# Routing of units 0 to 6 of the second mixer: from VectorE to GpSimd

### What does this kernel compute?

```python
x = x + _L1_conv_ref(_ln_c(x), ...)          # convolution, gates, scan over chunks of 16 tokens, norm, projection
t = _to_tokens(x)
t = t + _L1_ffn_ref(_ln_t(t), ...)

def _L1_ffn_ref(x, gate_w, gate_b, w1, b1, w2, b2):
    scores = jnp.einsum('bsd,de->bse', x, gate_w) + gate_b
    probs = jax.nn.softmax(scores, axis=-1)
    topk_vals, topk_idx = jax.lax.top_k(probs, 2)
    mask = jnp.sum(jax.nn.one_hot(topk_idx, 4), axis=-2)
    masked = probs * mask
    masked = masked / (jnp.sum(masked, axis=-1, keepdims=True) + 1e-09)
    h = gelu(jnp.einsum('bsd,edh->ebsh', x, w1) + b1[:, None, None, :])
    y = jnp.einsum('ebsh,ehd->ebsd', h, w2) + b2[:, None, None, :]
    return jnp.einsum('bse,ebsd->bsd', masked, y)
```

### What does the change do?

In steps 32+16u to 43+16u of units 0 to 6, GpSimd now does the parts 0 and 5 to 11. VectorE keeps the row sums, part 4 (scores, maximum, distances) and the piece of part 8 that reads the ranks from PSUM. Operations are rewritten where GpSimd's program needs it: a fused operation becomes two, a reduction over four experts becomes additions, comparisons of two tensors become a difference and a comparison with 0, and the reciprocal becomes a square and a power of -0.5. The row sums get two buffers in the arena. Semaphores are added between the engines (row_sums_set, and waits on var and gates in VectorE), and GpSimd waits once for mix_in. Unit 7 is routed as before.

```diff
@@ -318,11 +318,11 @@
         free_w2 = w2[:, :, :].rearrange("p a b -> p (a b)")
         of_unit = {}
         taken = 0
-        for name, n in (("sums", 6), ("mom", 5), ("gs", NEXP), ("gd", NEXP), ("ge", NEXP), ("sel", NEXP), ("gn", NEXP), ("gm", NEXP), ("beats", NPAIR), ("loses", 2), ("both", 2),
+        for name, n in (("mom", 5), ("gs", NEXP), ("gd", NEXP), ("ge", NEXP), ("sel", NEXP), ("gn", NEXP), ("gm", NEXP), ("beats", NPAIR), ("loses", 2), ("both", 2),
                         ("gcol", 5), ("chosen", NPAIR), ("ranks", NPAIR), ("slot_f", 1), ("slot", UNITS)):
             of_unit[name] = free_w2[:, taken:taken + n * UNIT].rearrange("p (a b) -> p a b", b=UNIT)
             taken += n * UNIT
-        of_unit["sums"] = of_unit["sums"].rearrange("p a b -> p (a b)").rearrange("p (a b) -> p a b", b=6)
+        of_unit["sums"] = part(2, UNIT, 6)
         of_unit["slot"] = of_unit["slot"].bitcast(U32)
         carry_before = stats[:, SIDE - 1, :]
         carry1, ends1 = (free_w2[:, taken + n * NPAIR:taken + (n + 1) * NPAIR] for n in range(2))
@@ -332,6 +332,7 @@
         ssm_in = sem("ssm_in")
         x_first = [sem(f"x_first{n}") for n in range(FIRST_PARTS - 1)]
         dve_chain, pool_chain, a_exp_ready = sem("dve_chain"), sem("pool_chain"), sem("a_exp_ready")
+        row_sums_set, pool_route_chain = sem("row_sums_set"), sem("pool_route_chain")
         series_chain, norm_chain, route_chain = sem("series_chain"), sem("norm_chain"), sem("route_chain")
         ones_set, prep_pe, prep_done = sem("ones_set"), sem("prep_pe"), sem("prep_done")
         stage_end, waited = sem("stage_end"), sem("waited")
@@ -763,6 +764,7 @@
             ch.link(pool.memset(xbc[:, :, :, CONV:XB], 0.0))
             pool.memset(rest[D:D + 2, :, :].bitcast(F32), 1.0).then_inc(ones_set, 1)
             pool.wait_ge(ones_set, 2)
+            pool.wait_ge(mix_in, 16 * 8)
 
             def steps_from(g, c, i):
 
@@ -783,6 +785,92 @@
                     pool.wait_ge(s["ex"], g * NQ + (i // Q + 1))
                 pool.tensor_tensor(st1[:, :, :], st[:, :, :],
                                    ex3[:, i // Q % 2, 2, i % Q, :].unsqueeze(2).to_broadcast([P, NH, HD]), ALU.mult).then_inc(s["s1"], 1)
+
+            ch_route = Chain(pool, pool_route_chain)
+
+            def route_unit(u, n):
+                t = of_unit
+                mine = rows_of_unit(u)
+                mo, gcol, picked, ranks, sums = t["mom"], t["gcol"], t["chosen"], t["ranks"], t["sums"][:, u % 2]
+                over_e = lambda a: a.unsqueeze(1).to_broadcast([P, NEXP, UNIT])
+                do, link = ch_route.done, ch_route.link
+                ch_route.wait()
+                if n == 0:
+                    pool.wait_ge(row_sums_set, u + 1)
+                    do(pool.tensor_tensor(mo[:, 0, :], sums[:, :, 1], sums[:, :, 4], ALU.add))
+                    do(pool.tensor_tensor(mo[:, 1, :], sums[:, :, 1], sums[:, :, 4], ALU.subtract))
+                    link(pool.tensor_tensor(mo[:, 2, :], sums[:, :, 2], sums[:, :, 5], ALU.add))
+                    do(pool.tensor_scalar(mine[:, :, COL_MEAN], mo[:, 0, :], 0.5, None, ALU.mult))
+                    link(pool.tensor_tensor(mo[:, 1, :], mo[:, 1, :], mo[:, 1, :], ALU.mult))
+                    link(pool.tensor_scalar(mo[:, 3, :], mo[:, 1, :], D / 4.0, None, ALU.mult))
+                    link(pool.tensor_tensor(mo[:, 3, :], mo[:, 3, :], mo[:, 2, :], ALU.add))
+                    pool.tensor_scalar(mo[:, 4, :], mo[:, 3, :], 1.0 / D, 1e-5, ALU.mult, ALU.add).then_inc(rt["var"], 1)
+                elif n == 5:
+                    pool.wait_ge(rt["dist"], G + u + 1)
+                    for first, a in ((0, 0), (3, 1), (5, 2)):
+                        k = NEXP - 1 - a
+                        do(pool.tensor_tensor(t["beats"][:, first:first + k, :], t["gd"][:, a, :].unsqueeze(1).to_broadcast([P, k, UNIT]), t["gd"][:, a + 1:NEXP, :], ALU.subtract))
+                    ch_route.wait()
+                    link(pool.tensor_scalar(t["beats"], t["beats"], 0.0, None, ALU.is_ge))
+                    do(pool.tensor_tensor(t["sel"][:, 2:4, :], t["beats"][:, 1:3, :], t["beats"][:, 3:5, :], ALU.add))
+                    do(pool.tensor_tensor(t["sel"][:, 0, :], t["beats"][:, 0, :], t["beats"][:, 1, :], ALU.add))
+                    do(pool.tensor_tensor(t["sel"][:, 1, :], t["beats"][:, 3, :], t["beats"][:, 4, :], ALU.add))
+                elif n == 6:
+                    do(pool.tensor_tensor(t["sel"][:, 0, :], t["sel"][:, 0, :], t["beats"][:, 2, :], ALU.add))
+                    do(pool.tensor_tensor(t["sel"][:, 1, :], t["sel"][:, 1, :], t["beats"][:, 0, :], ALU.subtract))
+                    do(pool.tensor_tensor(t["sel"][:, 2, :], t["sel"][:, 2, :], t["beats"][:, 5, :], ALU.subtract))
+                    link(pool.tensor_tensor(t["sel"][:, 3, :], t["sel"][:, 3, :], t["beats"][:, 5, :], ALU.add))
+                    do(pool.tensor_scalar(t["sel"][:, 0, :], t["sel"][:, 0, :], 2.0, None, ALU.is_ge))
+                    do(pool.tensor_scalar(t["sel"][:, 1, :], t["sel"][:, 1, :], 1.0, None, ALU.is_ge))
+                    do(pool.tensor_scalar(t["sel"][:, 2, :], t["sel"][:, 2, :], 0.0, None, ALU.is_le))
+                    link(pool.tensor_scalar(t["sel"][:, 3, :], t["sel"][:, 3, :], 1.0, None, ALU.is_le))
+                    if u:
+                        pool.wait_ge(rt["rank_read"], u)
+                    for first, a in ((0, 0), (3, 1), (5, 2)):
+                        k = NEXP - 1 - a
+                        i = pool.tensor_tensor(picked[:, first:first + k, :], t["sel"][:, a + 1:NEXP, :], t["sel"][:, a, :].unsqueeze(1).to_broadcast([P, k, UNIT]), ALU.mult)
+                        if a < 2:
+                            do(i)
+                    ch_route.wait()
+                    i.then_inc(rt["chosen"], 1)
+                elif n == 7:
+                    pool.wait_ge(rt["exp"], G + u + 1)
+                    do(pool.tensor_tensor(t["loses"], t["ge"][:, 0:2, :], t["ge"][:, 2:4, :], ALU.add))
+                    link(pool.tensor_tensor(t["gn"], t["sel"], t["ge"], ALU.mult))
+                    do(pool.tensor_tensor(t["both"], t["gn"][:, 0:2, :], t["gn"][:, 2:4, :], ALU.add))
+                    do(pool.tensor_tensor(gcol[:, 1, :], t["loses"][:, 0, :], t["loses"][:, 1, :], ALU.add))
+                elif n == 8:
+                    do(pool.tensor_scalar(gcol[:, 1, :], gcol[:, 1, :], 1e-9, None, ALU.mult))
+                    link(pool.tensor_tensor(gcol[:, 2, :], t["both"][:, 0, :], t["both"][:, 1, :], ALU.add))
+                    link(pool.tensor_tensor(gcol[:, 3, :], gcol[:, 1, :], gcol[:, 2, :], ALU.add))
+                    link(pool.tensor_tensor(gcol[:, 3, :], gcol[:, 3, :], gcol[:, 3, :], ALU.mult))
+                    link(pool.tensor_tensor(gcol[:, 0, :], gcol[:, 3, :], half_neg[:, 0:UNIT], ALU.pow))
+                    do(pool.tensor_tensor(t["gm"], t["gn"], over_e(gcol[:, 0, :]), ALU.mult))
+                    if u == UNITS - LATE_UNITS:
+                        do(pool.tensor_copy(carry_before, carry1))
+                elif n == 9:
+                    pool.wait_ge(rt["rank_read"], u + 1)
+                    pool.wait_ge(rt["chosen"], G + u + 1)
+                    link(pool.tensor_tensor(ranks, ranks, carry1.unsqueeze(2).to_broadcast([P, NPAIR, UNIT]), ALU.add))
+                    do(pool.tensor_tensor(carry1, carry1, ends1, ALU.add))
+                    do(pool.tensor_tensor(ranks, ranks, picked, ALU.mult))
+                    do(pool.tensor_tensor(gcol[:, 1, :], picked[:, 3, :], picked[:, 4, :], ALU.add))
+                    do(pool.tensor_tensor(gcol[:, 2, :], picked[:, 1, :], picked[:, 3, :], ALU.add))
+                    do(pool.tensor_tensor(gcol[:, 3, :], picked[:, 5, :], t["gm"][:, 2, :], ALU.mult))
+                    do(pool.tensor_tensor(gcol[:, 4, :], picked[:, 0, :], t["gm"][:, 1, :], ALU.mult))
+                elif n == 10:
+                    do(pool.tensor_tensor(gcol[:, 1, :], gcol[:, 1, :], t["gm"][:, 1, :], ALU.mult))
+                    do(pool.tensor_tensor(gcol[:, 2, :], gcol[:, 2, :], t["gm"][:, 2, :], ALU.mult))
+                    link(pool.tensor_tensor(ranks[:, 0:3, :], ranks[:, 0:3, :], ranks[:, 3:6, :], ALU.add))
+                    do(pool.tensor_tensor(gcol[:, 1, :], gcol[:, 1, :], gcol[:, 3, :], ALU.add))
+                    do(pool.tensor_tensor(gcol[:, 2, :], gcol[:, 2, :], gcol[:, 4, :], ALU.add))
+                    link(pool.tensor_tensor(t["slot_f"][:, 0, :], ranks[:, 0, :], ranks[:, 1, :], ALU.add))
+                    link(pool.tensor_tensor(t["slot_f"][:, 0, :], t["slot_f"][:, 0, :], ranks[:, 2, :], ALU.add))
+                    pool.tensor_copy(t["slot"][:, u, :], t["slot_f"][:, 0, :]).then_inc(rt["slots"], 1)
+                elif n == 11:
+                    do(pool.tensor_tensor(mine[:, :, COL_GA], gcol[:, 1, :], t["gm"][:, 0, :], ALU.add))
```

(28 more changed lines are left out.)

### What did one profiled run look like?

The page is one execution under the profiler, slowest core; times in us unless marked ns, Lnnn a source line. Parts: engine busy times, 40 slices in busy tenths (PEclk is TensorE's granted clock), DMA queues, the critical chain, the costliest instruction groups (busy, mean ns, idle before and its releaser), DMA issues. The chain is left out here.

```text
span 2003.9 us, 65487 instructions
## 1 busy us (share of the span) xinstructions
PE 1779.9 (89%) x25822; PEld 1421.9 (71%) x25822; DVE 1609.0 (80%) x5181; ACT 1110.8 (55%) x2203; POOL 1259.5 (63%) x1313
## 2 busy tenths in 40 slices
PE   4877958999999489999999999999999959999996
PEld 3665755777777378878777777777878646777775
DVE  6688788987778567889898897988898778777774
ACT  3344316777777455555555555555544236777774
POOL 3248656877787545444575656566665657777776
PEclk9677678999999789999999999999999669999998
DMA  9320023667555630000000000000000035655653
GB/s 145 106 78 30 30 70 128 193 215 225 178 184 187 138 52 3 4 3 3 8 11 8 12 10 11 9 12 11 12 11 12 13 128 163 205 187 182 193 185 123
DMA packets 95413, 174.31 MB, mean 87 GB/s; under 512 B 53256, under 2 KB 66550, under 8 KB 95108
## 3 DMA queue, kind: packets, MB, share of 16 engines
q10 hardware_dynamic: 21312, 102.00, 15.9%
q1 hardware_dynamic: 56516, 41.86, 9.0%
q0 software_dynamic: 17280, 26.26, 3.8%
HBM read 134.71 MB, written 36.72 MB: 86 GB/s over the span
## 5 line engine op out<-in xcount | busy, mean ns | idle before, releaser
L1178 PE MATMUL ps<-rounded 97*128 97x512 f32 (+4 forms) x952 | 388.8, 408 | 19.9 <-DMA rounded<-weights_by_expert 7.7
L1179 PE MATMUL ps<-rounded 97*128 97x512 f32 (+4 forms) x952 | 370.0, 389 | 0.0
L1180 PE MATMUL ps<-rounded 97*128 97x512 f32 (+4 forms) x952 | 369.7, 388 | 0.0
L953 ACT ACTIVATE rounded<-ps 128x512 fp32r<-128x512 f32 (+1 forms) x444 | 259.8, 585 | 193.1 <-PE ps L1180 121.9
L1270 PE MATMUL ps<-rounded 128*128 128x224 f32 (+1 forms) x2256 | 349.6, 297 | 3.3 <-DVE arena L1391 3.3
L2101 DVE TENSOR_TENSOR rounded<-arena,rounded 128x512 fp32r<-128x512 f32 (+1 forms) x321 | 251.0, 785 | 113.8 <-ACT arena L954 112.2
L1270 PEld LDWEIGHTS ps<-rounded 128*128 128x128 f32 x2256 | 304.2, 198 | 37.1 <-issue 4.9
L954 ACT ACTIVATE arena<-ps 128x512 f32<-128x512 f32 (+1 forms) x444 | 260.3, 586 | 0.0
L772 POOL TENSOR_TENSOR w<-arena,consts 128x384 f32<-128x384 f32 x128 | 107.4, 840 | 219.1 <-DVE arena L1475 219.1
L1178 PEld LDWEIGHTS ps<-rounded 97*128 97x128 f32 (+2 forms) x952 | 167.9, 176 | 76.6 <-issue 13.9
L704 POOL TENSOR_TENSOR rounded<-arena,rounded 128x512 fp32r<-128x512 f32 (+1 forms) x123 | 154.7, 1258 | 79.3 <-ACT arena L954 76.6
(11 more groups left out here) (361 smaller groups left out, 3890.3 us busy)
## 6 DMA issues: line engine op xcount, KB each, us to landing
rounded<-weights_by_expert ACTq DMA_DIRECT2D x148, 673.0 KB
arena<-rows SPq DMA_DIRECT2D x68, 208.0 KB, 3.1
residual<-in_x SPq DMA_DIRECT2D x16, 384.0 KB, 7.4
weights_by_expert<-rounded SPq DMA_DIRECT2D x8, 672.0 KB, 3.5
residual<-after_ffn SPq DMA_DIRECT2D x12, 384.0 KB, 7.5
w<-in_w SPq DMA_DIRECT2D x4, 576.0 KB
rows<-arena SPq DMA_DIRECT2D x11, 208.0 KB, 3.2
after_ffn<-arena POOLq DMA_INDIRECT x142
```

Of the source, the lines that this page charges most:

```text
L953: act.activation(hidr[:, 0, c, 0:width(t)], bank(UPS[step % len(UPS)])[:, 0:width(t)], ACT.Gelu)
L1178: pe.matmul(dst, left[0], right[0], start=start, stop=False)
L1179: pe.matmul(dst, left[1], right[0], start=False, stop=False)
L1180: return pe.matmul(dst, left[0], right[1], start=False, stop=stop)
```

### How fast was the old version?

| | us |
|---|---|
| time, median of 3 runs | 2146.17 (2134.62 to 2146.44) |
| span of the profiled execution | 2003.9 |
| TensorE busy in it | 1779.9 (89%) |
| VectorE busy | 1609.0 (80%) |
| ScalarE busy | 1110.8 (55%) |
| GpSimd busy | 1259.5 (63%) |

### What was expected?

The prediction took VectorE to set the pace at least part of the time where the change acts. Units give 45 us, the mixer's end costs about 5 us: 2146 - 40 = 2106 us, range 2076 to 2146.

### What happened to the run time?

New time over old: 1.0141, so slower.

The kernel became slower: 2156.86 us (median of 7 runs, 2151.04 to 2158.64) against 2137.05 us before (7 runs, 2129.04 to 2146.44), a ratio of 1.0141 with a 95% interval of 1.0107 to 1.0176. Every run after is longer than every run before.

The account below looks back on a forecast made before the run.

Parts of the forecast that it names:

- the delay by bursts: Mixer with routing: GpSimd's bursts delay the decayed state now and then, holding up VectorE; about half of 13 us a unit kept.
- 5 us at the end: End of the mixer, where short steps meet the serial chain on GpSimd: a cost of about 5 us.
- The idle time of 122 us in 500: GpSimd's wait for VectorE's time steps, taken to leave room for 17 to 20 us of routing a unit.
- The strongest way to the other side: GpSimd's bursts set the pace, traffic holds up VectorE: unit 3 us longer, end 10 us, about 2175 us; slower by over 1%: 0.12.
- The relief of VectorE: Units with routing: about 17 us a unit leaves VectorE, 13 us a unit possible, about half kept: 45 us over six to seven units.
- 113 x 2128 / 2412 = 100: A unit with routing, 113 us, would take about 100 us if TensorE alone set the pace.
- Held-up operations: VectorE's routing: much of 17 us a unit is operations held up 0.8 to 2.2 us on average, others of their size 0.16.

### Why was the prediction wrong?

The forecast was 2106 us, 40 us below the 2146 us known then; the kernel took 2156.86 us against 2137.05 us before in more runs, slower by a ratio of 1.0141.

**Main cause.** GpSimd runs its program in order, and the change put the new routing behind GpSimd's wait for the time steps of a group of four rows and in front of work that other engines need soon: the decayed state, the scaled inputs and the token norm. In parts 8 and 9 of unit 2 GpSimd stands idle for 7.6 us before the time steps, and then does 6.3 us of routing, 2.93 us of it one power of 16 columns, before the token norm is out. ScalarE stands idle for 4.5 us until that norm comes, VectorE behind it for 5.9 us, and TensorE then for 3.2 us. In 600 us ScalarE waits for the token norm for 32.9 us (before: not at all), and TensorE waits for VectorE for 21.1 us, up to 3.4 us at a time (before: 11.9 us, up to 1.8 us). With the same operations moved ahead of the wait, and nothing else changed, the kernel took 0.9924 of the time before (0.9876 to 0.9972) instead of 1.0141, ScalarE's wait for the token norm fell to 0.3 us, TensorE's waits for VectorE to 8.0 us, and the step of part 9 from 13.7 us to 8.6 us. The place alone is worth 2.2%, some 46 us (1.6 to 2.8% by the intervals; 1.9% by the medians). The Trainium skill, PSUM — Partial Sum Buffer, section Engine vs sequencer instructions, states that the queues of ScalarE, VectorE and GpSimd are "strict FIFO". The trace agrees, with GpSimd idle for 7.6 us while part 8, whose data were there, stood behind the waiting instruction; moved ahead of it, part 8 began 10.4 us before the time steps came.

**The step that failed: the delay by bursts.** The prediction said that bursts on GpSimd would delay the decayed state "now and then", and took off about half the gain and 5 us at the end for all costs. It compared sums: 70 us busy a unit, 17 to 20 us more, room in 100 us. These sums were about right: GpSimd's routing took 16 us a unit, and once routing ran GpSimd was 63 to 70% busy. What decides is where the idle time lies in the program and where the new work does. The idle time of 122 us in 500 that the prediction read as room ends at one instruction in each group of four rows, and the diff placed the call behind that instruction. The delay then comes in every unit. With the rows of a unit as steps, part 8 in step 8 and part 9 in step 9, step 9 grew by 8.1 us (13.7 against 5.6) and step 8 shrank by 3.3 us. Steps 12 to 15, in which GpSimd routes nothing, grew by 3.7 us as well, and with the parts ahead of the wait they were back at 27.9 us; what makes them longer stays open. With the power alone made a multiplication, the kernel took 1.0031 of before (0.9974 to 1.0089), 23 us less than with it (9 to 37 us by the intervals), where 7 x 2.7 = 19 us were shortened: within this noise, what stands behind the wait counts in full.

**The strongest way to the other side** was named in the prediction: bursts in program order ahead of the next decayed state, together with traffic that holds up VectorE for more than is taken away, 2175 us, and a chance of 0.12 for slower by over 1%. Its first half happened, at 2157 us; its chance was too low. Its second half did not: VectorE's busy time fell from 499 to 421 us in 600. The longest waits for GpSimd were not for the decayed state (VectorE, 19.7 us in 600) but for the two norms that ScalarE applies: the token norm (32.9 us) and the norm of the scan's output (47.4 us).

**The relief of VectorE: right in kind, half in size.** The prediction let a unit fall from 113 us towards 100, and credited 45 us of relief in all. With the parts ahead of the wait and, besides, the removed operations put back on VectorE as dead copies, the kernel took 1.0032 of before (0.9989 to 1.0075); with the parts ahead of the wait alone 0.9924. So the relief is worth 1.1%, 23 us (9 to 37 us by the intervals).

One term of the sum was read too large. 113 x 2128 / 2412 = 100 (a unit's length times TensorE's instructions in 100 us with and without routing) takes every TensorE instruction that is missing for room that VectorE's relief gives back. But in the stretch with routing, 1100 to 1200 us of the first trace, TensorE was busy for 93.3%, so only 6.7% of it, some 7.5 us a unit, was idle; most of the rest goes with its granted clock of 0.95. The relief did not bring the clock back: over 950 to 1550 us it was 0.93 in a second trace of the kernel before and 0.93 with the parts ahead of the wait, while TensorE's idle time fell from 34 to 24 us, and a unit from 118.8 to 116.5 us. This is read from single executions, and no run held the clock fixed.

```profile
950.00:1550.00 600.00, 576.45 (x12658) 469.78 (x12656) 456.59 (x1764) 306.41 (x600) 421.27 (x711) 0.93 0.03 9
```

This window is of the kernel with the parts ahead of the wait; the first number after the length is TensorE's busy time, and 0.93 the granted clock. The trace that the prediction was read from was also of a quick execution (2003.9 us, VectorE 89% busy and a clock of 0.97 over 600 us), while the second trace of the same kernel (2132.6 us, nearer to the timed runs) has 83% and 0.93.

Another reason is likely but was not tested: TensorE had work queued while VectorE was held up. Steps 0 and 1 of unit 2, before (second trace) and after, in windows:

```profile
1206.60:1214.60 8.00, 6.81 (x148) 5.50 (x147) 7.86 (x24) 3.01 (x6) 5.45 (x7) 1.00 0.02 9
1214.60:1220.10 5.50, 5.45 (x147) 4.58 (x147) 3.85 (x13) 5.00 (x11) 5.42 (x8) 1.00 0.02 4
```

```profile
1210.50:1215.00 4.50, 4.50 (x140) 4.14 (x138) 4.43 (x19) 1.12 (x3) 2.09 (x7) 1.00 0.01 2
1215.00:1224.80 9.80, 9.80 (x187) 7.97 (x182) 3.90 (x13) 6.43 (x13) 9.28 (x15) 1.00 0.03 9
```

The first number after the length is TensorE. Step 0 shrinks from 8.0 to 4.5 us when the held-up operations leave VectorE, and step 1 grows from 5.5 to 9.8 us, with TensorE busy in all of it and VectorE in 3.9 us. The boundary between steps moved; the sum is 13.5 before and 14.3 after. In accord with this, the kernel with only parts 0, 5 and 6 on GpSimd, behind the wait, took 0.9992 of before (0.9945 to 1.0040): nothing gained.

**Held-up operations.** The prediction read the long means of some VectorE operations (a 128x16 operation at 2.18 us on average where others take 0.16) as waits that the change removes. They do go, but that hold-up was worth less than its length, as the relief shows. In the first trace of before one such 128x16 operation runs from 1122.04 to 1124.94 us, and GpSimd's 128x768 product from 1123.40 to 1124.90 us: the two end together. With the operations put back on VectorE such lengths are back too (up to 2.34 us for a 128x96 sum). The Trainium skill, GPSIMD Engine Reference, section 1, Specifications, says that GpSimd's SBUF interfaces are "Shared with VectorE" and names VectorE instructions with two SBUF inputs among those that contend. The long operations meant here have two SBUF inputs, so the traces are in accord, though no run here took GpSimd's traffic away to prove it. Two inputs are not the whole of it: a 128x48 operation with one input also took up to 1.85 us (0.16 us at least).

**The clock.** Behind a stall of TensorE of 3.2 us in unit 2 the granted clock was 0.50, the 1.2 GHz level, for 8 us. Over 950 to 1550 us it was 0.91 after the change, 0.93 in the second trace before and 0.93 with the parts ahead of the wait. TensorE's idle time in those 600 us was 42 us after, 34 us before and 24 us with the parts ahead of the wait (600 less its busy time). So the clock probably adds to the loss, but no experiment parts it from the stalls. A low clock is also not the mark of the bad place: with the parts ahead of the wait it was 0.63 over 1234 to 1248 us, where TensorE was busy for 13.04 of 14 us.

**The account.** In parts of the time before: relief of VectorE -1.1%, GpSimd's routing in a good place +0.3%, its place behind the wait +2.2%, together +1.4%. The three come to the measured change by construction, since they are the differences along one chain of kernels (0.9924 from 1.0032, 1.0032 from 1, 1.0141 from 0.9924); their sum proves nothing, and each is uncertain by 0.4 to 0.65%. The relief was measured with the routing in the good place only. With the gates' operations left out as well as the parts moved ahead, the kernel took 0.9849 (0.9801 to 0.9897); as its interval overlaps that of 0.9924, what those operations still cost stays open.

How much of the 2.2% goes through the token norm, the norm of the scan's output or the decayed state was not tried one by one, but the traces narrow it. Over 950 to 1550 us ScalarE waited for the token norm for 32.9 us after the change (1.0141 of before), 12.5 us with the power made a multiplication (1.0031), 9.3 us with parts 7 to 11 back on VectorE (0.9992) and 0.3 us with the parts ahead of the wait (0.9924). VectorE's wait for the decayed state falls in the same order: 19.7, 6.3, 4.7 us and none. The wait for the norm of the scan's output was 47.4, 50.2, 42.3 and 31.0 us: it stays long in kernels that lost nothing clear, so it is the least likely of the three. Whether the routing would do as well behind the token norm as ahead of the wait was not tried.

### What carries over to other kernels?

Before work is moved to an engine with idle time, find the instruction that ends its idle time, and put the work ahead of it if its inputs are there. Here the same operations behind that instruction made the kernel slower (1.0141), and ahead of it faster (0.9924), with GpSimd 66% and 70% busy over 600 us. Read an engine's room as its idle time, and what it loses to a lower granted clock apart from it. And compare the span of a trace with the timed runs before shares are read from it: this one was 130 us short, with VectorE 89% busy where a second trace had 83%.

### What did the runs show of the hardware?

A power on GpSimd costs by the column: 1.03 us for 128x4, 2.93 us for 128x16, 5.49 us for 128x32, about 0.16 us for each column more, where a 128x16 product takes 0.22 us. In this program that one operation was almost half of the 6.3 us of routing that stood in front of the token norm in parts 8 and 9. In two executions of the kernel before, unchanged, the mixer's 128 rows took 848.9 us and 895.6 us, at granted clocks of 0.917 and 0.885 over the whole kernel.
